# One-core metaformer block: a rearranged schedule, with TensorE transposes that nobody reads

**Profile.** How to read it: one execution, slowest core, us unless ns; L and a number is a source line. 1 busy time by engine, 2 the same in 40 slices (tenths; PEclk the granted TensorE clock), 3 DMA queues, 4 the chain that set the end, 5 groups by cost and what they waited for, 6 DMA issues and landing times.

```text
span 77.7 us, 1369 instructions
## 1 busy us (share of the span) xinstructions
PE 62.6 (81%) x497; PEld 38.6 (50%) x497; DVE 37.0 (48%) x85; ACT 32.5 (42%) x66; POOL 28.7 (37%) x48
## 2 busy tenths in 40 slices
PE   2997996699999899799899988599894999237900
PEld 2965854467562666465556563356552555013400
DVE  3025336816256556667784578792743200850040
ACT  6014534031015767646635773553855248101040
POOL 4707940059988998920373022200033000300000
PEclk9999999955555999999999999999999999995555
DMA  1863000000000000000000000000102000010001
GB/s 15 217 130 114 0 0 0 0 1 2 0 0 2 9 0 2 1 5 2 0 8 2 1 1 2 4 9 26 43 2 68 8 0 0 0 67 0 0 0 67
DMA packets 3374, 1.57 MB, mean 20 GB/s; under 512 B 1576, under 2 KB 3368, under 8 KB 3368
## 3 DMA queue, kind: packets, MB, share of 16 engines
q1 hardware_dynamic: 2640, 1.48, 6.7%
q10 hardware_dynamic: 696, 0.00, 0.5%
q0 software_dynamic: 32, 0.00, 0.0%
HBM read 0.92 MB, written 0.52 MB: 19 GB/s over the span
## 4 chain that ended last, share of the span: by engine, by line
PE 48%; POOL 22%; DVE 14%; issue 7%; ACT 6%; POOLq 0%; DVEq 0%
PE M L532 11%; POOL pick L209 8%; PE OB L555 7%; POOL pick L230 6%; PE E L539 5%; PE XB L602 4%; DVE zz L388 4%; PE M L453 3%; PE XB L598 3%; PE XA L476 3%; POOL K L215 3%; DVE mx L373 3%; ACT ex L321 2%; POOL Q L217 2%; DVE ot L397 2%
## 5 line engine op out<-in xcount | busy, mean ns | idle before, releaser
L373 DVE TENSOR_REDUCE mx<-M 128x2 f32<-128x512 f32 x32 | 20.5, 683 | 12.3 <-PE M L532 12.2
L321 ACT ACTIVATE ex<-E 128x512 f32<-128x512 f32 x32 | 17.4, 595 | 15.9 <-PE E L539 15.9
L532 PE MATMUL M<-K,Q 32*128 32x256 f32 x128 | 21.0, 450 | 2.2 <-DVE mx L373 1.2
L539 PE MATMUL E<-Q,K 32*128 32x256 f32 x128 | 19.1, 417 | 0.4 <-ACT ex L321 0.3
L532 PEld LDWEIGHTS M<-K,Q 32*128 32x128 f32 x128 | 13.0, 210 | 8.7 <-issue 3.8
L539 PEld LDWEIGHTS E<-Q,K 32*128 32x128 f32 x128 | 11.5, 193 | 2.1 <-issue 1.3
L209 POOL TENSOR_SCALAR pick<-qidx_f 128x128 f32<-128x128 f32 x16 | 10.2, 642 | 1.2
L247 POOL TENSOR_TENSOR res<-yr,x 128x256 f32<-128x256 f32 x3 | 2.2, 731 | 19.8 <-DVE yr L439 19.8
L555 PE MATMUL OB<-ex,vp 128*32 128x256 f32 x128 | 8.6, 385 | 0.1
L439 DVE TENSOR_TENSOR yr<-XB,r 128x256 f32<-128x256 f32 x4 | 1.7, 424 | 11.1 <-ACT r L307 11.1
L598 PE MATMUL XB<-ot,wx_t 128*128 128x256 f32 x8 | 2.7, 418 | 4.1 <-DVE ot L397 4.1
(11 more groups left out here) (76 smaller groups left out, 71.7 us busy)
## 6 DMA issues: line engine op xcount, KB each, us to landing
xs<-in_x_dram SPq DMA_DIRECT2D x4, 128.0 KB, 2.4
Q<-mxt SPq DMA_DIRECT2D x32, 1.0 KB
out_dram<-res SPq DMA_DIRECT2D x4, 128.0 KB, 1.8
wqkv_n<-in_L_conv_Wqkv_dram SPq DMA_DIRECT2D x1, 192.0 KB, 3.0
wproj_n<-in_L_conv_Wproj_dram SPq DMA_DIRECT2D x1, 64.0 KB, 2.8
wffn_n<-in_L_ffn_W_dram SPq DMA_DIRECT2D x1, 64.0 KB, 2.6
qidx_i<-in_L_ffn_qidx_dram SPq DMA_DIRECT2D x1, 64.0 KB, 2.5
bin<-in_L_conv_bqkv_dram ACTq DMA_DIRECT2D x3, 0.5 KB
```

The costliest lines, as they stand in the source:

```text
L321: act.activation(ex[:, w % NE, :, :].rearrange("p t q -> p (t q)"), E[:, w % NX, :], ACT.Exp, scale=float(D) ** -0.5).then_inc(ex_ok, 1)
L373: dve.tensor_reduce(mx[:, g % 2, :].rearrange("p (t i) -> p i t", t=NT)[:, i], M[:, n % NM, :].rearrange("p (t k) -> p t k", t=NT), AX_X, ...
L532: last = pe.matmul(M[:, (n + k) % NM, t * T:(t + 1) * T], Q2[r, b, e, t * P:(t + 1) * P], K1[r, b, e, :], start=True, stop=True)
L539: last = pe.matmul(E[:, (w + k) % NX, t * T:(t + 1) * T], K1[r, bv, ev, t * P:(t + 1) * P], Q2[r, bv, ev, :], start=True, stop=True)
```

**Timings so far.**

| | us |
|---|---|
| median of 3 runs (79.65 to 81.05) | 79.67 |
| profiled execution | 79.58 |
| its span, first to last instruction | 77.7 |
| TensorE matmuls busy | 62.6 (81%) |
| VectorE, ScalarE, GpSimd busy | 37.0, 32.5, 28.7 |

**Computes.**

```python
# x: (4, 128, 16, 16) -> tokens t: (4, 256, 128)
x = x + attention(_ln_c(x))          # inside: LayerNorm, t @ Wqkv.T + bqkv, 8 heads,
                                     # softmax(Q K^T / 4) V, @ Wproj.T + bproj
t = _to_tokens(x)
w_lora = NF4_TABLE[qidx].reshape(-1, 16) * scales[:, None]
t = t + (_ln_t(t) @ w_lora.T) @ W.T
x = _from_tokens(t, x)
```

**Modification.** E trails M by three steps instead of four, and the order of the units in E is no longer swapped. Row maxima are turned and sent for each unit rather than for each pair, and TensorE waits for each M buffer by itself. The tables that place the image work are new, as is GpSimd's order: the masks of image 1 come after nine picks, those of image 2 before the adding-up of the picks. The quantised indices are loaded before the projection weights.

At the end, the last image is worked in two halves of 128 tokens, with the last scores in banks of M, and with two products (JOIN) formed ahead, so that its centred value and its feed-forward come straight from the attention output. The group that the diff calls keep_warm, transposes of the identity matrix, has 18 calls at the start (10 before), five in each of steps 0 to 2, and 3, 5 and 2 in the tail.

The core of the diff:

```diff
--- before.py
+++ after.py
@@ -37,9 +37,8 @@
-    LAG = 4
-    Q4 = 4
-    assert C == P and NT == 2 and D == 16 and T == 256 and LAG % 2 == 0
+    LAG = 3
+    assert C == P and NT == 2 and D == 16 and T == 256 and LAG % 2 == 1
...
+        CENTRE = {2: 2, 6: 3}
+        VARIANCE = {3: 2, 8: 3}
+        KQ = {1: 1, 4: 2, 10: 3}
+        VALUES = {2: 1, 6: 2, 12: 3}
+        WX, BPV, W2, JOIN = 0, 1, 9, 14
+        OUT = {10: 0, 14: 1}
+        FFN = {12: 0}
+        HQ = T // 2
...
             sp.dma_start(xs[:, 0, :], x_v[0]).then_inc(x_in[0], 16)
             sp.dma_start(wqkv_n[:, :, :], wqkv.rearrange("(a p) c -> p a c", p=P)).then_inc(wqkv_in, 16)
             sp.dma_start(xs[:, 1, :], x_v[1]).then_inc(x_in[1], 16)
+            sp.dma_start(qidx_i[:, :], qidx).then_inc(nf4_in, 16)
+            sp.dma_start(scale_s[:, :], scales.rearrange("(o j) -> o j", o=P)).then_inc(nf4_in, 16)
             sp.dma_start(wproj_n[:, :], wproj).then_inc(wproj_in, 16)
             sp.dma_start(wffn_n[:, :], wffn).then_inc(wffn_in, 16)
-            sp.dma_start(qidx_i[:, :], qidx).then_inc(nf4_in, 16)
-            sp.dma_start(scale_s[:, :], scales.rearrange("(o j) -> o j", o=P)).then_inc(nf4_in, 16)
...
+            for u in range(NU):
+                sp.wait_ge(mxt_ok, u + 1)
...
-                for i in range(NR):
-                    sp.dma_start(Q2[32 * i + row:32 * i + row + 1, b, e, :], mxt[i::16, g % 2, :]).then_inc(m_in[g % 2], 16)
+                for i in row_groups(u):
+                    sp.dma_start(Q2[32 * i + row:32 * i + row + 1, b, e, :], mxt[i::32, u % 2, :]).then_inc(m_in[u % 2], 16)
...
+            picks(0, 9)
+            mask(1)
+            picks(9, len(NF4))
+            mask(2)
+            n, half = 1 + len(NF4), len(NF4) // 2
...
+            pool.tensor_tensor(lora_s[:, :, :], pick[:, 0, :].rearrange("o (j k) -> o j k", k=NF4_BLOCK),
+                               scale_s[:, :].unsqueeze(2).to_broadcast([P, C // NF4_BLOCK, NF4_BLOCK]),
+                               ALU.mult).then_inc(lora_ok, 1)
+            divide(0)
+            mask(3)
+            pool.wait_ge(bpv_ok, 1)
+            pool.tensor_scalar(xb[:, :], xs[:, L, :], bpv[:, 0:1], None, ALU.add).then_inc(xb_ok, 1)
...
+            exponentials(NU - 3)
+            rstd2(1)
+            half_exponentials(28, 0, E[:, 0, :])
...
+            half_exponentials(31, 1, M[:, 1, :])
+            square2(2)
...
+                turn_maxima(s)
...
+            def divide_half(h, bank):
+                dve.wait_ge(pe_av, 9 + h)
+                dve.transpose(z_h[h], bank[:, :, 0:HQ]).then_inc(zz_ok, 1)
+                dve.wait_ge(zz_ok, L + 1 + h)
+                dve.reciprocal(d_h[h], z_h[h][:, :, :, D]).then_inc(rden_ok, 1)
...
+                dve.tensor_tensor(n_h[h].rearrange("p k (e d) -> p e k d", e=2), z_h[h][:, :, :, 0:D],
+                                  d_h[h].unsqueeze(3).to_broadcast([P, 2, 4, D]), ALU.mult).then_inc(zn_ok, 1)
...
+            divide_half(0, OB)
+            divide_half(1, XA)
+            scaled(2)
...
-                            last = pe.matmul(M[:, (n + k) % NM, t * T:(t + 1) * T], Q2[r, b, e, t * P:(t + 1) * P],
+                            if t == 0 and n + k >= NM:
+                                pe.wait_ge(max_ok, n + k + 1 - NM)
+                            last = pe.matmul(M[:, (n + k) % NM, t * T:(t + 1) * T], Q2[r, b, e, t::2],
...
+                            bank = E[:, (w + k) % NX, :] if w < 2 * NU - 2 else M[:, k, :]
...
+            pe.wait_ge(ident_ok, 1)
+            keep_warm(18, M[:, 0, 0:P])
+            centre(0)
+            pe.wait_ge(wqkv_in, 16)
+            for a in range(3):
+                last = turn(E[:, 0, a * C:(a + 1) * C], wqkv_n[:, a, :])
+            last.then_inc(pe_w, 1)
+            variance(0)
+            pe.wait_ge(w_ok, 1)
+            pe.wait_ge(affine_in, 32)
+            for p in range(3):
+                last = pe.matmul(E[:, 1, p:p + 1], w3_t[:, p, :, :].rearrange("c h d -> c (h d)"), bcol[:, 0:1],
+                                 start=True, stop=True)
+            last.then_inc(pe_b3, 1)
+            centre(1)
+            keep_warm(4, M[:, 0, 0:P])
...
+            for s in range(NU):
+                scores(s)
...
+                if s < LAG:
+
+                    keep_warm(5, E[:, 0, 0:P])
...
+                if s % 2 and s >= 5:
+                    attend((s - 5) // 2)
...
+            scores(NU)
+            feed_forward(1)
+            scores(NU + 1)
+            project_out(2)
+            scores(NU + 2)
+            attend_half(6, 0, OB)
+            centre2(2)
+            attend_half(6, 1, XA)
+            attend_half(7, 0, OB)
+            attend_half(7, 1, XA)
+            feed_forward(2)
...
+            def fixed_part(h):
+                pe.matmul(last_bank[h][:, 0:HQ], cmat[:, :], xb[:, half(h)], start=True, stop=False)
+
+            def centred(h):
+                pe.wait_ge(ot_ok, L + 1 + h)
+                pe.matmul(last_bank[h][:, 0:HQ], wj_t[:, 0, :], ot[:, 1, half(h)], start=False, stop=True).then_inc(pe_xc2, 1)
+
+            def sums(h):
+                pe.matmul(last_x1[h], wproj_t, ot[:, 1, half(h)], start=True, stop=True)
+                pe.matmul(last_y[h], w2c_t[:, :], xb[:, half(h)], start=True, stop=False)
+                pe.matmul(last_y[h], wj_t[:, 1, :], ot[:, 1, half(h)], start=False, stop=True).then_inc(pe_x1y, 1)
+
+            def last_variance(h):
+                pe.wait_ge(sq2_ok, L + 1 + h)
+                pe.matmul(last_bank[h][:, T:T + HQ], jmat[:, :], sq2[:, 1, half(h)], start=True, stop=True).then_inc(pe_y, 1)
+
+            pe.wait_ge(xb_ok, 1)
+            pe.wait_ge(yr_ok, 2)
+            fixed_part(0)
+            fixed_part(1)
+            keep_warm(3, M[:, 1, 0:P])
+            centred(0)
+            keep_warm(5, M[:, 1, 0:P])
+            centred(1)
+            pe.wait_ge(sq2_ok, L + 1)
+            sums(0)
+            last_variance(0)
+            last_variance(1)
+            keep_warm(2, M[:, 1, 0:P])
+            sums(1)
```

More of the change, by code:

```diff
@@ L125, in metaformer_kernel @@
             "pe_x1", "x1_ok", "pe_xc2", "sq2_ok", "pe_y", "ln2_ok", "r2_ok", "yr_ok", "res_ok"))
-        stored = sem("stored")
+        last_ok, stored = sem("last_ok"), sem("stored")
         L = B - 1
         STEPS = NU + LAG
-        def group_of(unit):
-            return unit // 2
+        CENTRE = {2: 2, 6: 3}
[6 more added lines that the diff above has]
+        HQ = T // 2
+        bank_xc = lambda b: XB if b in (1, 2) else XA
+        M2 = M[:, 2, :].rearrange("p (a q) -> p a q", a=2)
+        bank2 = lambda b: M2 if b == 2 else XB
+        last_bank = (XB[:, :, :].rearrange("p a q -> p (a q)"), E[:, 0, :])
+        last_x1 = (last_bank[0][:, HQ:2 * HQ], E[:, 1, 0:HQ])
+        last_y = (last_bank[0][:, 3 * HQ:4 * HQ], E[:, 1, HQ:2 * HQ])
         def row_groups(unit):
             return (2 * (unit % 2), 2 * (unit % 2) + 1)
[L137 to L160, removed]
         block = ctx.enter_context(nc.Block())
@@ L178, in store @@
                 sp.dma_start(out_v[b], res[:, b, :]).then_inc(stored, 16)
-            for g in range(NGRP):
-                b, e = divmod(g, 2)
-                sp.wait_ge(mxt_ok, g + 1)
+            for u in range(NU):
+                b, e = divmod(u // 2, 2)
+                sp.wait_ge(mxt_ok, u + 1)
                 row = 16 * (1 - e)
-                for i in range(NR):
-                    sp.dma_start(Q2[32 * i + row:32 * i + row + 1, b, e, :], mxt[i::16, g % 2, :]).then_inc(m_in[g % 2], 16)
-                if g == 6:
+                for i in row_groups(u):
+                    sp.dma_start(Q2[32 * i + row:32 * i + row + 1, b, e, :], mxt[i::32, u % 2, :]).then_inc(m_in[u % 2], 16)
+                if u == 14:
                     store(0)
-            for b in range(1, B):
+            for b in range(1, L):
                 store(b)
-            sp.wait_ge(stored, 16 * B)
+            for h in range(2):
+                sp.wait_ge(last_ok, h + 1)
+                sp.dma_start(out_v[L][:, h * HQ:(h + 1) * HQ], res[:, L, h * HQ:(h + 1) * HQ]).then_inc(stored, 16)
+            sp.wait_ge(stored, 16 * (B + 1))
         @block.gpsimd
@@ L218, in mask @@
                                        ALU.mult, ALU.add).then_inc(q2_ok, 1)
[L220 to L247, removed]
@@ new lines, in divide, with add_back @@
+            def divide(b):
+                pool.wait_ge(rden_ok, b + 1)
+                if b >= 2:
+                    pool.wait_ge(ot_ok, b - 1)
+                pool.tensor_tensor(zn[:, b % 2, :, :].rearrange("p k (e d) -> p e k d", e=2), zz[:, b % 2, :, :, 0:D],
+                                   rden[:, b % 2, :, :].unsqueeze(3).to_broadcast([P, 2, 8, D]), ALU.mult).then_inc(zn_ok, 1)
+            def add_back(b):
+                pool.wait_ge(yr_ok, b + 1)
+                pool.tensor_tensor(res[:, b, :], yr[:, b % 2, :], x1[:, b % 2, :], ALU.add).then_inc(res_ok, 1)
```

(271 more changed lines are left out.)

165 lines of the change are left out of this document (39 added, 126 removed).

**Estimate beforehand.** TensorE was taken to bound the kernel through the middle. Last scores near 57.5 us and a tail of about 12.2 us gave a span of 69.7 us; with 1.9 us between span and time, 71.5 us, range 68.8 to 76.0.

**After the run.** Run time went down by 12.5%.

The changed kernel takes 69.8 us, the median of four runs (69.5 to 69.97); the kernel before takes 79.77 us in the comparison. The ratio is 0.875, with a 95% interval of 0.871 to 0.880. The profiled execution took 69.5 us, with a span of 67.4 us.

What follows compares the result with a forecast made beforehand.

Steps and rivals of the forecast that it cites:

- steps 0 to 2: First three steps after the first scores: about 2.3 us each, the added transposes included.
- the tail: From the end of the last scores to the last store: about 12.2 us, against 13.3 before.
- The stages of the forecast: First scores at 11.2 us, step 15 ending near 52, last scores ending near 57.5, then a tail of 12.2 us.
- TensorE bounds the kernel: Through the middle, 33 to 64 us, TensorE's matmuls are busy for 27.29 of 31 us at full clock.
- the joint steps: Thirteen steps after steps 0 to 2, up to step 15: 2.6 us each.
- GpSimd's part: In the early steps, GpSimd's masks for image 2 no longer stand behind the adding-up; no separate size given.
- the transposes in the first steps: Fills in steps 0 to 2 should hold TensorE's clock up, where it was 0.59 from 19 to 27 us.
- The delay of the start: Eight more transposes delay the first scores by about 1.7 us, less some 0.3 from a normalisation brought forward.
- The way to no gain: After the start, clock halves for 10 us (about 4.5 us); maxima's DMAs stall joint steps 0.3 us each; both: 80 us.

**Why the prediction was right, and where its reasons were not.**

The time was forecast as 71.5 us, within 68.8 to 76.0, and came to 69.8; faster was right. The span was forecast as 69.7 us and came to 67.4. The stages of the forecast (69.6 us by its own terms) were off both ways and partly cancelled.

**The main cause is the order of the work: TensorE no longer waits.** Its idle time in the span fell from 15.1 to 6.0 us, which is 9.0 of the 10.3 us that the span lost. With every new transpose removed, the new order took 66.9 to 71.6 us in four runs, with a middle of 69.4, against 69.8 for the whole change. With two products moved one step earlier, TensorE waited 2.2 us for the turned attention output, and 0.5 us once more, and the kernel took 72.7 us. That TensorE bounds the kernel, and that the new order would let it run through, was foreseen and held: the joint steps, which compute both scores, were put at 2.6 us and took 2.55 (33.14 us for thirteen). So did GpSimd's part: in the kernel before its masks of image 2 were ready at 33.1 us and step 8 waited for them; in the new order they are made before the picks are added up, and step 8 begins at 30.7 us without a wait. What the other parts of the new order are worth one by one, the work of the last image in halves among them, no run separates.

TensorE's busy time hardly changed (62.6 and 61.4 us), but that hides two changes. In the fastest run without any new transposes it was busy for 58.0 us, 4.6 us less than in the kernel before, part of whose work ran at half clock; the 33 new transposes took 3.4 of these back. So the full clock is part of the gain, now that TensorE and no longer GpSimd sets the pace of the first steps, and it came with the order.

**That the transposes in the first steps hold the clock up failed.** With those of steps 0 to 2 taken out and the 18 at the start kept, all four runs had a mean granted clock of 1.000 and took 68.7 us: the transposes cost 1.1 us. In the old order the same transposes brought no gain either: 81.0 to 81.4 us in four of five runs, against 79.5 to 80.9 in most runs of the kernel before. There the half clock lay from 15.3 to 25.6 us, beside a chain of GpSimd's work from 16.5 to 33.1 us that step 8 had to wait for in any case. Before the clock fell in the old kernel, TensorE had been busy for 4.98 of 6.30 us (9.0 to 15.3), with two pauses of 0.68 and 0.64 us, one for VectorE's maxima and one for image 1's normalisation; in the new order without any new transposes it was busy for 6.34 of 6.55 us from the first scores on. So the new order closed these pauses: it brings image 1's normalisation and variance forward, and TensorE waits for each buffer of M by itself. That the pauses made the clock fall is likely and not shown: in one of the four runs without any new transposes the mean clock was 0.926, and no trace of it was kept. With the transposes in, steps 0 to 2 were put at 2.3 us each and took 2.56.

**The delay of the start came out near the forecast, by luck in part.** Eight more transposes were to delay the first scores by 1.7 us, less 0.3, to 11.2 us. In four profiled runs with 18 transposes the first scores came at 10.71, 10.75, 11.05 and 11.20 us, against 9.76 before. In the earliest of the four the eight took 1.71 us, as forecast, and the new order ahead of the first scores gave back 0.36. The rest of the difference is where the half rate of the start ended, which the forecast did not consider: in that run the centring and the variance of the first image behind the transposes took 1.13 us instead of 1.53, as more of them ran at the full rate.

**The tail was mis-sized.** It was put at 12.2 us and took 10.6, which is most of the distance to the measured time. The forecast gave no terms for it, so which of them was too long stays open. What the run shows is that TensorE worked through all of the first 7.5 us of it at full clock, where before it was busy for 6.1 of 13.3 us and the last part ran at half clock. The transposes in the tail had no share: without them the tail took 10.5 us and the kernel 69.6 us.

The way to no gain, a clock that halves for 10 us together with stalls behind the maxima's transfers, did not occur: no wait of TensorE for these transfers is in the new kernel's list.

What the eight extra transposes at the start bring, as far as these runs show, is steadiness. In the four kernels that have 18 the runs lie within 0.8 us of one another (68.64 to 68.88, 69.14 to 69.9, 69.5 to 69.97, 72.45 to 73.15); with only ten at the start the new order spread from 68.2 to 70.6 us, and with no other new transposes either from 66.9 to 71.6 us. In profiled runs the half rate of the start ended at 4.5 us and at 10.9 us with ten in the new order, and from 5.4 to 7.1 us with 18. That the slower of the unprofiled runs are those with a late rise is inferred from two profiled ones, and not shown for each.

**What to carry to other kernels.**

When TensorE bounds a kernel, look first at who it waits for, and place each product a step or more behind the engine that feeds it; here one step of slack at two places was worth 2.9 us. Before paying for a stretch at half clock, ask whether it is on the path: here it lay beside another engine's work. Work that is there to keep the clock up should be tested by taking it out, one place at a time, with an eye on the spread of the runs as well as on their middle; here fifteen transposes cost 1.1 us and the clock stayed up without them. A higher mean clock is no gain by itself: in the kernel before, the runs at 0.93 took about 1 us longer than those at 0.88.

**What the runs showed of the hardware.**

TensorE began every profiled run slow: ten transposes took 2.39 or 2.40 us, 0.24 us each, and while the slow stretch lasted a pair of 256-column products took 1.0 to 1.2 us, against 0.59 to 0.70 us for such a pair later in the same runs, which fits its two clock levels of 1.2 and 2.4 GHz. The Trainium skill says the same in "TensorE: Matmul & The Clock Gate", Part 1: "the default state is throttled, and activity releases the throttle"; the traces agree. The granted clock in the records does not show that first stretch: the run whose pairs took over 1.0 us until 10.9 us has a mean granted clock of 1.000. At a start, the durations of equal instructions are to be read, not the clock's row.

The end of that stretch moved from run to run with identical instructions ahead of it. In two kernels with ten transposes at the start, these and the centring of the first image came first, at the same times to 0.01 us. The rise came near 4.5 us in one run and near 10.9 us in the other, in which TensorE had been busy without a pause from 1.5 us on.
